# A graph-attention layer on one core: biases by ScalarE's queue, part of f2 by TensorE, and the last quad finished in pairs

### What does this kernel compute?

```
in_fts = W @ x.T                       # x is 4096 x 128, adj is 4096 x 4096 int32
f1 = (w1 @ in_fts).T + b1              # one number per node
f2 = (w2 @ in_fts).T + b2
logits = f1 + f2.T
coefs = softmax(leaky_relu(logits) + where(adj > 0, 0, -1e9))
out = layernorm(x + coefs @ x)
```

### What was edited?

The two one-element loads of b1 and b2 go from GpSimd's queue to ScalarE's, ahead of ScalarE's loads of x; their matmul comes ahead of the turns of x, and one copy brings v and the biases together. Until now TensorE gave f2 of column blocks 0 and 1 and VectorE that of blocks 2 to 7; now TensorE gives that of blocks 0 and 2, and VectorE that of 1 and 3 to 7. Four steps of the head change places: f1 of block 2 comes before the turn of block 3, the turn of block 5 before the widening of the first statistics (both TensorE), the squares of chunk 3 before the split of chunk 2 (ScalarE), and the cast of tile 1 before the low half of chunk 3 (VectorE). In the tail, tiles 0 and 1 of the last quad are finished as a pair; for tiles 2 and 3, ScalarE evacuates only the minus bank, and VectorE reads the plus bank itself, scaling and adding in one instruction (`join`), after the tiny term was put on the minus half (`lift`). Tiles 0 to 2 are normalised by ScalarE, tile 3 by VectorE, and the last tile's four stores are shared by two queues. GpSimd stores ahead of its row scales in the loop.

```diff
-        F2_AT = FIRST * KB
+        F2_PE = (0, 2)
+        F2_AT = (FIRST * KB, NK - FIRST * KB)
...
+        def store_last(eng, c, w, g):
+
+            eng.dma_start(out_g[NQ - 1, g][:, c:c + w],
+                          post[g * SQ:(g + 1) * SQ, 1, 0, c:c + w, 0:D]).then_inc(last_stored, 16)
 
...
-                for c in range(QT):
-                    sp.wait_ge(last_ready, c + 1)
+                for i, (c, w) in enumerate(((0, 2), (2, 1))):
+                    sp.wait_ge(last_ready, i + 1)
                     for g in range(G):
-                        sp.dma_start(out_g[NQ - 1, g][:, c],
-                                     post[g * SQ:(g + 1) * SQ, 1, 0, c, 0:D]).then_inc(last_stored, 16)
+                        store_last(sp, c, w, g)
+                sp.wait_ge(tile_ready, 1)
+                for g in range(G // 2):
+                    store_last(sp, QT - 1, 1, g)
                 sp.wait_ge(out_stored[0], 16 * G * (NQ // 2 - 1))
                 sp.wait_ge(out_stored[1], 16 * G * (NQ // 2 - 1))
-                sp.wait_ge(last_stored, 16 * G * (QT + 1))
+                sp.wait_ge(last_stored, 16 * G * 4)
...
             pool.memset(ident[:, :], 0.0).then_inc(ident_zero, 1)
-            pool.dma_start(brow[:, 0:1], b1.partition_broadcast(1)).then_inc(brow_in, 16)
-            pool.dma_start(brow[:, 1:2], b2.partition_broadcast(1)).then_inc(brow_in, 16)
...
                 rows(0, 0)
                 with pool.Fori(1, NQ // 2) as turn:
+                    store(2 * turn - 2, 0)
                     rows(2 * turn - 1, 1)
-                    store(2 * turn - 2, 0)
+                    store(2 * turn - 1, 1)
                     rows(2 * turn, 0)
-                    store(2 * turn - 1, 1)
-                for c in range(QT):
-                    pool.wait_ge(last_var_ready, c + 1)
-                    pool.tensor_tensor(rstd_l[:, c:c + 1], vpe_l[:, c:c + 1], mhalf[:, 0:1],
+
+                for i, (c, w) in enumerate(((0, 2), (2, 1), (3, 1))):
+                    pool.wait_ge(last_var_ready, i + 1)
+                    pool.tensor_tensor(rstd_l[:, c:c + w], vpe_l[:, c:c + w], mhalf[:, 0:w],
                                        ALU.pow).then_inc(last_rstd_ready, 1)
+                    if c < QT - 1:
+                        pool.tensor_scalar(nmr_l[:, c:c + w], mv[:, 1, c:c + w, 0], -1.0, None,
+                                           ALU.mult).then_inc(last_scale_step, 1)
+                        pool.wait_ge(last_scale_step, 2 * i + 1)
+                        pool.wait_ge(last_rstd_ready, i + 1)
+                        pool.tensor_tensor(nmr_l[:, c:c + w], nmr_l[:, c:c + w], rstd_l[:, c:c + w],
+                                           ALU.mult).then_inc(last_scale_step, 1)
...
             act.dma_start(wrow[1:2, :], w2).then_inc(w12_in, 16)
+            act.dma_start(brow[:, 0:1], b1.partition_broadcast(1)).then_inc(brow_in, 16)
+            act.dma_start(brow[:, 1:2], b2.partition_broadcast(1)).then_inc(brow_in, 16)
...
             xT_out(3)
-            act.wait_ge(f2l_ready, 2)
+            act.wait_ge(f2l_ready, 4)
             act.activation(de[:, :], f2l[:, :], ACT.Exp, scale=NEG_SLOPE).then_inc(exp_ready, 1)
...
             xT_out(7)
+            square(3)
             split_x(1, 2)
             signs(1, 1, between=lambda: split_x(1, 3))
-            square(3)
             rows_out()
...
                 quad(NQ - 2, 0, (LEAD,) * 2)
-                for c in range(QT):
-                    evacuate(NQ - 1, 1, c)
-                    if c == 2:
-                        normalise(NQ - 2, 0)
+                def evacuate_minus(c):
+
+                    t = NT - QT + c
+                    act.wait_ge(minus_made, t - EARLY + 1)
+                    act.activation(post[:, 1, 1, c, :], ps[:, 2 * c + 1, 0:2 * DV], ACT.Copy,
+                                   scale=ac[:, 1, t:t + 1]).then_inc(sums_out, 1)
+
+                def normalise_last(i, c, w):
+                    act.wait_ge(last_scale_step, 2 * (i + 1))
+                    for k in range(c, c + w):
+                        rows = post[:, 1, 0, k, 0:D]
+                        ins = act.activation(rows, rows, ACT.Identity, bias=nmr_l[:, k:k + 1],
+                                             scale=rstd_l[:, k:k + 1])
+                    ins.then_inc(last_ready, 1)
+
+                evacuate(NQ - 1, 1, 0)
+                evacuate(NQ - 1, 1, 1)
+                evacuate_minus(2)
+                normalise(NQ - 2, 0)
+                normalise_last(0, 0, 2)
+                evacuate_minus(3)
+                normalise_last(1, 2, 1)
+                act.wait_ge(tile_ready, 1)
+                for g in range(G // 2, G):
+                    store_last(act, QT - 1, 1, g)
             with act.Else():
                 P_nat = sgn[:, :].rearrange("p t n -> p (t n)").bitcast(F32)
                 with act.Fori(0, NT) as t:
...
-            def f2_sum(h):
-                dve.wait_ge(xv_ready, h)
-                dve.tensor_reduce(f2raw[:, h * CN:(h + 1) * CN], xv_chunk(h), AX_X, ALU.add).then_inc(f2raw_ready, 1)
+            def f2_products(i, n0, n1):
+
+                w = n1 - n0
+                dve.wait_ge(xl_in[n0 // CN], 16 * A)
+                dve.tensor_tensor(xv.rearrange("p (n d) -> p n d", n=NK)[:, n0:n1, :],
+                                  xl.rearrange("p (n d) -> p n d", n=NK)[:, n0:n1, :],
+                                  vsb[:, None, 0:D].to_broadcast([P, w, D]), ALU.mult).then_inc(xv_ready, 1)
+                dve.wait_ge(xv_ready, i + 1)
+                dve.tensor_reduce(f2raw[:, n0:n1], xv.rearrange("p (n d) -> p n d", n=NK)[:, n0:n1, :], AX_X,
+                                  ALU.add).then_inc(f2raw_ready, 1)
+
+            def f2_biased(src, n0, n1):
+                dve.tensor_scalar(f2l[:, n0:n1], src, b12[:, 1:2], None, ALU.add).then_inc(f2l_ready, 1)
 
             def f2_rows():
...
             dve.wait_ge(w12_made, 1)
-            dve.tensor_copy(w12[:, :], ps[:, 6, 256:258]).then_inc(w12_ready, 1)
+            dve.tensor_copy(w12[:, :], ps[:, 7, 256:258]).then_inc(w12_ready, 1)
             dve.wait_ge(v_made, 1)
-            dve.tensor_copy(vsb[:, :], ps[:, 6, 0:D + 2]).then_inc(vsb_ready, 1)
+            dve.tensor_copy(vsb[:, :], ps[:, 6, 0:D + 4]).then_inc(vsb_ready, 1)
             dve.wait_ge(vsb_ready, 1)
 
-            xv_product(1)
-            f2_sum(1)
-            dve.wait_ge(b12_made, 1)
-            dve.tensor_copy(b12[:, :], ps[:, 6, D + 2:D + 4]).then_inc(b12_ready, 1)
-            xv_product(2)
-            f2_sum(2)
-            dve.wait_ge(b12_ready, 1)
+            f2_products(0, KB, 2 * KB)
+            f2_products(1, 3 * KB, 4 * KB)
+            f2_products(2, 2 * CN, 3 * CN)
             dve.wait_ge(f1_made, 1)
-            dve.tensor_scalar(f2l[:, 0:F2_AT], ps[:, 0, F2_AT:2 * F2_AT], b12[:, 1:2], None,
-                              ALU.add).then_inc(f2l_ready, 1)
+            f2_biased(ps[:, 0, F2_AT[0]:F2_AT[0] + KB], 0, KB)
+            dve.wait_ge(f2raw_ready, 1)
+            f2_biased(f2raw[:, KB:2 * KB], KB, 2 * KB)
             dve.wait_ge(consts_ready, 2)
             spread_f1(0, 0, FIRST * KB, 0, 0)
-            xv_product(3)
-            f2_sum(3)
-            dve.wait_ge(f2raw_ready, BCH - 1)
-            dve.tensor_scalar(f2l[:, F2_AT:], f2raw[:, F2_AT:], b12[:, 1:2], None, ALU.add).then_inc(f2l_ready, 1)
-            dve.wait_ge(f2l_ready, 2)
+            f2_products(3, 3 * CN, 4 * CN)
+            dve.wait_ge(f2_made, 1)
+            f2_biased(ps[:, 7, F2_AT[1]:F2_AT[1] + KB], 2 * KB, 3 * KB)
+            dve.wait_ge(f2raw_ready, 4)
+            f2_biased(f2raw[:, 3 * KB:], 3 * KB, NK)
+            dve.wait_ge(f2l_ready, 4)
             dve.tensor_reduce(stat[:, 0:1], f2l[:, :], AX_X, ALU.max)
             dve.tensor_reduce(stat[:, 1:2], f2l[:, :], AX_X, ALU.min, negate=True).then_inc(stat_ready, 1)
             f2_rows()
...
             dve.tensor_reduce(xt1[:, :], xt8[:, :], AX_X, ALU.add).then_inc(xt1_ready, 1)
+
+            cast(1, 1, 0)
             low_x(1, 3)
-
-            cast(1, 1, 0)
             combine(1, 1)
             dve.wait_ge(f1n_ready, G)
             dve.tensor_reduce(stat[:, 2:3], f1n[:, :], AX_X, ALU.max, apply_absolute_value=True)
...
                 q, s = NQ - 1, 1
+                steps = 0
+
+                def step(ins):
+                    nonlocal steps
+                    steps += 1
+                    ins.then_inc(last_step, 1)
+
+                def finish(c, w):
+
+                    total, rows = post[:, s, 1, c:c + w, DV:2 * DV], post[:, s, 0, c:c + w, 0:D]
+                    step(dve.scalar_tensor_tensor(out=total, in0=low_part(c, w), scalar=1.0 / LOW,
+                                                  in1=post[:, s, 0, c:c + w, 0:DV], op0=ALU.mult, op1=ALU.add))
+                    dve.wait_ge(last_step, steps)
+                    step(dve.reciprocal(rec_l[:, c:c + w], total[:, :, D]))
```

(112 more changed lines are left out.)

### Where does the old version spend its time?

How to read it: one execution, slowest core, us unless ns; L and a number is a source line. 1 busy time by engine, 2 the same in 40 slices (tenths; PEclk the granted TensorE clock), 3 DMA queues, 4 the chain that set the end, 5 groups by cost and what they waited for, 6 DMA issues and landing times.

```text
span 277.3 us, 5927 instructions
## 1 busy us (share of the span) xinstructions
PE 257.2 (93%) x2163; PEld 224.5 (81%) x2163; DVE 245.8 (89%) x321; ACT 195.6 (71%) x284; POOL 72.2 (26%) x91
## 2 busy tenths in 40 slices
PE   3979949899999999999999999999999999999960
PEld 3979738688888888888888888888888888888850
DVE  1898999987998899999999999999999999999752
ACT  2669899949999999995699559955995592131310
POOL 4000046930000023002800280028002810181610
PEclk9999989999999999999999999999999999999995
DMA  6999999999999999999999999999999999101120
GB/s 198 265 303 307 307 304 291 270 270 314 319 327 327 328 326 320 319 320 322 324 344 336 345 287 275 321 310 292 337 325 326 290 271 304 45 4 34 30 68 20
DMA packets 22626, 73.64 MB, mean 266 GB/s; under 512 B 3154, under 2 KB 4308, under 8 KB 22612
## 3 DMA queue, kind: packets, MB, share of 16 engines
q1 hardware_dynamic: 11344, 35.20, 42.5%
q10 hardware_dynamic: 9860, 34.61, 41.3%
q0 software_dynamic: 1408, 3.67, 4.9%
HBM read 71.37 MB, written 2.10 MB: 265 GB/s over the span
## 4 chain that ended last, share of the span: by engine, by line
PE 39%; DVE 38%; ACT 8%; issue 8%; DMA 2%; POOL 1%; ACTq 1%; DVEq 1%; POOLq 0%
PE ps L1006 39%; DVE mn L677 11%; DVE msk L690 7%; DVE mn L682 7%; ACT sgn L448 3%; ACT bt L500 2%; DVE post L800 2%; ACT post L478 2%; DMA msk<-in_x 2%; DVE ybt L815 1%; DVE f2raw L627 1%; DVE bns L820 1%; DVE sgn L623 1%; DVE post L802 1%; DVE ntot L805 1%
## 5 line engine op out<-in xcount | busy, mean ns | idle before, releaser
L1006 PE MATMUL ps<-bt,msk 128*128 128x258 f16 x2048 | 233.0, 275 | 2.4 <-DVE msk L690 2.3
L1006 PEld LDWEIGHTS ps<-bt,msk 128*128 128x128 fp8e5 x2048 | 201.3, 98 | 33.3 <-issue 2.7
L448 ACT ACTIVATE sgn<-f2b,nf1l 128x1024 int8<-128x1024 f32 x128 | 136.6, 1147 | 5.6 <-POOL flag L391 4.3
L677 DVE TENSOR_SCALAR mn<-nat 128x4096 int8<-128x4096 int32 x32 | 73.0, 2282 | 2.2 <-DMA nat<-in_adj 1.9
L398 POOL TENSOR_SCALAR nmr<-mv 128x4 f32<-128x4 f32 x7 | 12.6, 1802 | 148.5 <-DVE mv L824 148.5
L570 ACT ACTIVATE post<-ps,ac 128x258 f32<-128x258 f32 x64 | 26.6, 470 | 25.8 <-PE ps L1006 25.8
L682 DVE SCALAR_TENSOR_TENSOR mn<-sgn,mn 128x1024 uint32<-128x1024 uint32 x32 | 39.2, 1225 | 3.8 <-ACT sgn L448 2.8
L690 DVE STREAM_TRANSPOSE msk<-mn 128x1024 uint32<-128x1024 uint32 x32 | 39.8, 1245 | 2.6
L577 ACT ACTIVATE ybt<-ybt,nmr,rstd 128x128 f32<-128x128 f32 x28 | 11.6, 485 | 30.1 <-POOL nmr L403 30.0
L695 DVE TENSOR_SCALAR msk<-msk 128x1024 uint32<-128x1024 uint32 x32 | 22.2, 695 | 1.0
L409 POOL DMA_DIRECT2D out<-ybt x24 | 21.7, 911 | 4.0 <-issue 3.8
(11 more groups left out here) (108 smaller groups left out, 110.9 us busy)
## 6 DMA issues: line engine op xcount, KB each, us to landing
nat<-in_adj SPq DMA_DIRECT2D x64, 512.0 KB, 14.0
nat<-in_adj ACTq DMA_DIRECT2D x64, 512.0 KB, 16.4
xn<-in_x POOLq DMA_DIRECT2D x4, 512.0 KB, 19.3
out<-ybt POOLq DMA_DIRECT2D x24, 64.0 KB, 7.2
msk<-in_x SPq DMA_DIRECT2D x8, 128.0 KB, 4.1
msk<-in_x ACTq DMA_DIRECT2D x8, 128.0 KB, 4.4
out<-ybt SPq DMA_DIRECT2D x4, 64.0 KB, 1.8
out<-post SPq DMA_DIRECT2D x16, 16.0 KB, 1.5
```

The source lines that it names most:

```text
L448: ins = act.activation(sgn[:, c, g * JA:(g + 1) * JA], f2b[:, :], ACT.Sign, bias=nf1l[:, bass.ds(G * t + g, 1)], scale=-1.0)
L677: dve.tensor_scalar(mn[:, c % 2], nat[:, c], 0, EDGE, ALU.is_gt, ALU.mult).then_inc(cast_done, 1)
L1006: ins = pe.matmul(ps[:, 2 * c + m, 0:2 * DV], mask_f[c][m][:, n // KB, n % KB, :], btv[m][:, n, :], start=(n == 0), stop=(n == NK - 1))
```

### How fast was the old version?

| what | value |
|---|---|
| time, median of 3 runs | 279.02 us |
| the profiled execution's own time | 279.0 us |
| its span in the profile | 277.3 us |
| TensorE busy (matmul) | 257.2 us, 93% |
| VectorE busy | 245.8 us, 89% |
| ScalarE busy | 195.6 us, 71% |
| GpSimd busy | 72.2 us, 26% |
| HBM read | 71.37 MB |

### Faster or slower?

Change in run time: -1.3%.

The changed kernel takes 275.55 us, the median of 4 runs (274.53 to 276.15), against 279.02 us before; the ratio is 0.9868 with a 95% interval of 0.9835 to 0.9900.

A forecast was written before the change was run, and what follows sets the result against it. TensorE's unbroken matmul run was taken to set the time, leaving only its start and its tail to change. From 279.0 us, 2.2 us (tail) and 1.5 us (head) were subtracted, giving 275.3 us, range 273.9 to 277.2.

The forecast's parts named there:

- TensorE's unbroken run sets the time, and only its start and what follows it can change: TensorE runs matmuls without a gap from 53.26 to 268.22 us; only the run's start and what follows it can change.
- GpSimd's new order in the loop: GpSimd storing ahead of its row scales in the loop was said to lie off the path; no gain was counted.
- The evacuation and the lift leave the chain behind the last matmul, 1.2 us: Tail: ScalarE's two evacuations (0.84 us, 0.9 with hand-over) and the 0.29 us lift leave the path, together 1.2 us.
- The last stores gain 1.0 us by sharing two queues: Tail: the four stores after the last normalisation, 4.7 us to the end, shared by two queues, take 1.0 us less.
- The head gives 1.5 us: Before the unbroken run: VectorE's waits of 0.80 and 0.46 us filled, squares moved into a ScalarE gap; put at 1.5 us.
- the loads of b1 and b2 push ScalarE's half of x back by about 0.4 us, so I count almost nothing: Head: VectorE's f2 work can start a chunk earlier, but the bias loads delay x about 0.4 us; almost nothing counted.
- The exchanges of steps in the head fill real waits: Head: reordered steps fill VectorE's waits of 0.80 us (first signs) and 0.46 us (chunk 3's split); squares free ScalarE 1 us.
- The strongest way to the other side: Late x, delayed tables and lower clock before the run lose about 3 us: 279.8 us; slower by over 0.2% given 0.03.

### Why was the prediction right in its sum and wrong in two of its terms?

The forecast was 275.3 us, the kernel takes 275.55 us. **The main cause is the tail: with the tail's edits alone, the kernel takes 276.27 us, 2.8 us of the 3.5 us gained.** By the traces the tail gives 3.0 us: 1.2 us because the evacuation and the lift leave the chain, 1.1 us because the third tile's stores no longer stand ahead of the last ones on their queue, and 0.7 us because two queues share the last ones. The total came out by luck: the stores were forecast 0.8 us too small and the head 1.0 us too large.

**TensorE's unbroken run sets the time, and only its start and what follows it can change: right.** The run lasts 214.96 us before (53.26 to 268.22) and 214.97 us after (52.75 to 267.72). Of the span's 3.5 us, 0.5 us lie before it and 3.0 us behind it. GpSimd's new order in the loop was rightly left out of the sum: the run is as long with it as without it.

**The evacuation and the lift leave the chain behind the last matmul, 1.2 us: right.** From the last matmul to the end of the last normalisation it took 4.36 us before and 3.20 us after.

**The last stores gain 1.0 us by sharing two queues: the sharing about right, the sum too small, since the stores gain 1.8 us.** What was missing is not a larger effect of the second queue but a second cause. I took the 4.7 us between normalisation and end for the four stores' own. In fact eight issues of 0.42 us stood on SyncE's queue from 271.8 us on, four of them the third tile's, because VectorE normalised that tile only behind the fourth's statistics. With that one normalisation moved forward in the old kernel, the time fell from 279.07 to 278.15 us, and the stretch from the last normalisation to the end took 3.6 us instead of 4.7 us. The second queue gives the other part: with the last four stores of the changed kernel put back on one queue, that stretch took 3.6 us instead of 2.9 us. The Trainium skill, "DMA: Bandwidth & Descriptors", section "Issuing engines are not separate DMA queues", says that starting transfers from several engines saves only the time of issuing them. By that rule two queues save two issues, 0.84 us by the 0.42 us of one issue here; the traces show 0.7 us, so they agree.

**The head gives 1.5 us: too large, since it gave 0.5 us by the traces (0.7 us by the medians, 276.27 us with the tail alone against 275.55 us).** The step that failed is "the loads of b1 and b2 push ScalarE's half of x back by about 0.4 us, so I count almost nothing". The two issues moved ScalarE's first x transfer by 0.6 us, from 1.76 to 2.37 us, and the first turn of x by 1.07 us, from 5.70 to 6.77 us. Behind it moved what hangs on the first turn: ScalarE issues its half of the first adj tile only once that turn is there (6.86 us before, 7.93 us after), and the cast of that tile, which had waited for nothing, waited 0.87 us. With the two loads left out (and with them the biases), the changed kernel takes 274.03 us, 1.5 us less, and its run begins at 50.99 us instead of 52.75 us. That is what the loads on this queue cost, not the 0.0 us that I booked. Most of it, 1.2 us of the 1.8 us by which the cast moved, came down VectorE's own chain, which starts on the same x: its last step ahead of that cast started at 21.31 us with the loads and at 20.09 us without, while the wait for adj grew only from 0.31 to 0.87 us. In another execution with the loads, that of the changed kernel with its last stores on one queue, the first turn started at 7.22 us, and the cast waited for nothing and still began at 22.19 us. In the old order of the head the same loads cost less, 0.8 us (276.54 against 275.77 us), and there the executions overlap.

**The exchanges of steps in the head fill real waits: right.** With three of them put back, the changed kernel takes 276.54 us, 1.0 us more, and VectorE's waits return: 0.56 us for the first signs, 0.46 us for the split of chunk 3 and 0.40 us for the plus table. Without the bias loads, the same three are worth 1.7 us (275.77 against 274.03 us). So the head's gross gain was about 2.2 us (276.27 us with the tail alone, 274.03 us with all but the loads), more than the 1.5 us that I had put down without adding it up from terms, and the loads took 1.5 us of it back. The remaining 0.5 us lie with the other steps of the head (the new split of the f2 work, the fourth exchange), which no run took apart.

**The strongest way to the other side (late x, longer waits, lower clock, 3 us lost in the head)** began as described, with x a microsecond late, but the waits that the exchanges fill outweighed that, and the granted clock was not lower: in the changed kernel it was 1.00 of full speed between 35 and 42 us, where it had been 0.78.

What stays open: x was issued 0.6 us later on ScalarE's queue, and the turn that waits for it started about 1.1 us later. In the three executions with the bias loads the first turn of x started at 6.39, 6.77 and 7.22 us, in the five without them on ScalarE's queue at 5.39 to 5.93 us, so the direction is clear and the factor is not. No run left the loads on GpSimd's queue in the changed kernel or tried them in a third place, such as behind ScalarE's x transfers. And adj was late by 1.08 us in one execution without the loads, so late adj may be part of the wider scatter of the changed kernel (274.5 to 276.2 us, where the kernel before had 278.9 to 279.6 us beside it); that was not tested.

### What carries over to other kernels?

Before you put a price on the last store, list what the queue that issues it still has to issue: a tile finished late hands its stores to the queue just ahead of the last ones. A small transfer at the top of a queue costs its issue time to everything behind it, here 0.6 us for two, and what is issued only after the first data has been used is late as well. Small loads behind the large ones that start the chain, or on a queue that nobody waits for, should avoid that; no run here tried it. When several waits are removed together, ask which one will end last next: in the changed kernel's trace a late adj tile took the place of the late signs.

### What did the runs show of the hardware?

An unexpected thing is that TensorE's clock did not matter where it fell. The stretch from 35 to 42 us, first of the kernel before, then of the changed one (span, then busy time and instructions of each engine, granted clock, DMA share, GB/s):

```profile
35.00:42.00 7.00, 3.48 (x18) 2.20 (x17) 6.93 (x11) 6.59 (x21) 3.22 (x4) 0.78 1.03 303
```

```profile
35.00:42.00 7.00, 4.54 (x36) 3.38 (x36) 6.96 (x12) 6.60 (x22) 3.37 (x4) 1.00 1.04 321
```

In the kernel before, TensorE had been idle for most of the time from 35.2 to 39.0 us and then ran for a part of the stretch at the lower of its two levels (1.2 GHz): 16 matmuls from 39.01 us took 3.54 us. In the changed kernel the clock stayed at 2.4 GHz, and the 16 took 1.95 us. So they did in the kernel before with only the third tile's normalisation moved forward in the tail, which has the head of before: its granted clock in the same stretch was 1.00, though its gap was nearly as long, from 35.9 to 39.1 us. The changed order of the head is thus not needed to keep the clock up, and why it fell in the one execution stays open. The 1.6 us do not appear in the time, because the unbroken run behind them waits for VectorE's transpose. It begins at 53.26 us where the clock had fallen and at 53.28 us where it had not:

```profile
53.28 6.98 PE L1008 MATMUL ps<-bt,msk 128*128 128x258 f16 x61 [1.87 <-DVE msk L690]
```
